# Adding x to the node rows during layer 1's sums instead of at the end of a two-layer graph network

## The chip, the cores and the metric

One core of a Trainium2 chip runs the whole kernel. Its engines are TensorE (PE; its weight loads are PEld), VectorE (DVE), ScalarE (ACT), GpSimd (POOL) and SyncE (SP). The metric is the device time of one execution in microseconds, as the median of several runs.

## The reference

There are 12500 nodes with 128 features each and 200000 edges, sorted by their target node, each with one of 8 relations. Two layers run one after the other, and the sum of their result and x is normalised:

```python
def _rgcn_conv(x, src, dst, et, basis, comp, root, bias):
    W = einsum('rb,bio->rio', comp, basis)
    xw = einsum('ni,rio->nro', x, W)
    msgs = xw[src, et]
    # per node: the mean over the edges of each relation, summed over the relations
    agg = mean.reshape(N_NODES, N_REL, HIDDEN).sum(axis=1)
    return agg + x @ root + bias

h = x
for l in range(2):
    h = relu(_rgcn_conv(h, src, dst, edge_type, basis[l], comp[l], root[l], bias[l])) + h
out = layernorm(x + h)        # over the 128 features, eps 1e-5
```

Everything is float32.

## The kernel before

Node features are kept turned: `hT` holds feature by node, 128 partitions by 12500 columns, and `aggT` the sums of the running layer in the same layout. For each layer a table `products` in memory holds the product of every node row with each of the 8 relation matrices.

*The sums of a layer.* GpSimd gathers the rows of the table that the edges need, 128 edges a tile, into a ring of 100 tiles in on-chip memory (`gather`, line 384). At most ten gathers are in flight, and SyncE passes on each group of five when it has landed and the ring slots that come next are free (`pass_on`, lines 483 to 496): a slot is free when ScalarE has weighed the tile in it. The sums go through 208 batches of 8 steps, a step being a tile or its part in one window of 128 nodes. ScalarE reads the schedule of a batch from memory into registers and scales each tile by the edges' weights (`weigh_batch`, lines 598 to 611). It waits at each half batch until TensorE has used the rows of two batches before. VectorE compares node numbers for half a batch at a time (`four_steps`, lines 994 to 1001). TensorE multiplies the weighed rows by that comparison (`scatter`, line 794), which gives each node's sum over the tile in PSUM. VectorE adds that to `aggT`, one batch later (`add_step`, line 1010). It too reads its columns from memory, once a batch (`columns`, line 1014). All engines go through the batches with `over_batches`: six unrolled, a loop of six, and the rest.

During layer 0's sums the nodes that are finished are already turned into layer 1's table, once every two batches (`new_nodes`, `multiply_slots`, `keep_slots`). During layer 1's sums nothing else runs.

*The end.* When all sums of layer 1 are there, VectorE and GpSimd take turns at chunks of 512 nodes to make the new `hT` (lines 1057, 430 and 434). TensorE turns it back to rows by a multiplication with the identity (line 829) and adds x by a second one into the same PSUM bank (line 830). For this ScalarE loads x chunk by chunk into `final_x`, which lies where `onehot` was: four chunks as soon as the last matmul of the sums is done, and one after each square root (lines 640 to 650). VectorE takes mean and variance (lines 322 and 325), ScalarE the root (line 648), VectorE the factors (lines 333 and 334), ScalarE normalises (line 658) and SyncE stores. TensorE has eight PSUM banks for this and uses one again when its chunk is normalised.

Of the kernel before, what the change touches and what calls it, by code (L numbers as in the profile page):

```python
# [10 lines left out]
P = 128  # L11
# [5 lines left out]
def build(nc, x, srcT, src_tail, etT, et_tail, dst_ends, dst, et, basis, comp, root, bias, out):  # L17
    N, H = x.shape
# [10 lines left out]
    BATCHES = -(-(TILES + WINDOWS - 1) // BATCH)  # L29
# [14 lines left out]
    CH = 512  # L44
    CHUNKS = -(-N // CH)
# [2 lines left out]
    BIG = 100000.0  # L48
    assert max(TILES, GROUPS * P) <= COUNT_BITS
    NODE_TILES = -(-N // P)  # L50
    STAGES = 6
    UNROLL = 6
    SLOT_BUFS = 3
    SPARSE = 192
    DENSE = 2
# [5 lines left out]
    SLOTS = max([WINDOWS] + [i + 1 + WINDOWS - c for i, c in enumerate(COMPLETE_AT_LEAST)])  # L61
# [25 lines left out]
    with ExitStack() as ctx:  # L87
# [3 lines left out]
        def sem(name):  # L91
            return ctx.enter_context(nc.semaphore(name))

        hT = sb("hT", [P, NODES])
# [6 lines left out]
        onehot = sb("onehot", [P, 2 * BATCH, P])  # L101
        S = sb("S", [P, 2, BATCH * P])
# [4 lines left out]
        ident = sb("ident", [P, P])  # L107
# [25 lines left out]
        NB = 8  # L133
# [4 lines left out]
        bank = [ctx.enter_context(nc.psum_tensor(f"bank{i}", [P, 512], F32)) for i in range(8)]  # L138
# [5 lines left out]
        a = 0  # L144
# [43 lines left out]
        pair_in = aggT[:, 0:GROUPS * 2 * R].rearrange("p (b t s) -> p b t s", b=GROUPS, t=2)  # L188
        assert GROUPS * 2 * R <= N - 2 * COLS
        pad_row = rows[0:1, SPAN + 3:SPAN + 5, 0:R - TAIL]  # L190
        final_x = onehot[:, :, :].rearrange("p (a b) o -> p a (b o)", a=4)

        iota_done, const_done = sem("iota_done"), sem("const_done")
        cleared = sem("cleared")
# [15 lines left out]
        rel_made, table_turned, table_kept = sem("rel_made"), sem("table_turned"), sem("table_kept")  # L210
        v_made, ln_ready, ln_done = sem("v_made"), sem("ln_ready"), sem("ln_done")
        var_ready, std_ready = sem("var_ready"), sem("std_ready")
        x_again = [sem(f"x_again{k}") for k in range(4)]
        out_done = [sem(f"out_done{k}") for k in range(4)]

        class Layer:
# [15 lines left out]
        layers = [Layer(n) for n in range(LAYERS)]  # L232

        def move_rows(eng, dram, sbuf, c, to_dram, done):

            whole = width(c) // P * P
            for lo, n, w in ((0, P, whole), (whole, width(c) - whole, width(c) - whole)):
                if w:
                    d = dram[c * CH + lo:c * CH + lo + w, :].rearrange("(t p) f -> p t f", p=n)
                    s = sbuf[0:n, lo:lo + w // n * H].rearrange("p (t f) -> p t f", f=H)  # L240
                    eng.dma_start(*((d, s) if to_dram else (s, d))).then_inc(done, 16)
# [7 lines left out]
        def stores(k, upto=CHUNKS):  # L249

            return sum(moves(c) for c in range(k, upto, 4))

        def over_batches(eng, body, slots_of=None):

            for b in range(UNROLL):
                body(b, b, b >= 2)
                if slots_of and b % 2:
                    slots_of(b, b // 2, 1)
            turns = (SPARSE if slots_of else BATCHES) // UNROLL
            with eng.Fori(1, turns) as i:  # L260
                for u in range(UNROLL):
                    body(i * UNROLL + u, u, True)
                    if slots_of and u % 2:
                        slots_of(i * UNROLL + u, i * SLOT_BUFS + u // 2, 1, (u // 2, i))
            for b in range(turns * UNROLL, BATCHES):
                body(b, b % UNROLL, True)
                if slots_of:
                    slots_of(b, slot_batch.index(b), DENSE)

        def last_slots(slots_of):  # L270

# [28 lines left out]
        def tile_nodes_of(i):  # L300
            return slice(i * P, min(N, i * P + P))
# [228 lines left out]
        def _(act):  # L530
# [67 lines left out]
            def weigh_batch(L, b, u, late):  # L598

                _, v = nc.values_load_multi_w_load_instructions(  # L600
                    step_tile[bass.ds(b * BATCH, BATCH), :].rearrange("(a s) c -> a (s c)", a=1),
                    engines=[mybir.EngineType.Activation], min_val=0, max_val=(RING - 1) * P,
                    skip_runtime_bounds_check_because=TRUE_BY_SCHEDULE)
                for k in range(BATCH):
                    if k % 4 == 0:
                        act.wait_ge(L.landed, v[2 * (k + 3)] & COUNT_BITS)
                        act.nop(nofuse=True)
                        if late:
                            act.wait_ge(L.scattered, 2 * (b - 2) + k // 4 + 1)
                    s.activation(rows[0:R, u % 2 * BATCH + k, :], ring[0:R, bass.ds(v[2 * k + 1], P)], ACT.Copy,  # L610
                                 scale=relnorm[0:R, 1, bass.ds(b * BATCH + k, 1)]).then_inc(L.weighted, 1)
# [25 lines left out]
            for j in range(SLOTS, SLOTS + SLOT_BUFS):  # L637
                act.wait_ge(layers[1].stored[j % SLOT_BUFS], 16 * (j // SLOT_BUFS))
                act.sem_inc(slot_landed, 1)
            over_batches(act, lambda b, u, late: weigh_batch(layers[1], b, u, late))  # L640

            act.wait_ge(layers[1].scattered, 2 * BATCHES)
            for c in range(4):
                move_rows(act, x, final_x[:, c], c, False, x_again[c])
            def deviation(c):
                q, m = c % NB, len(parts(c))
                act.wait_ge(var_ready, c + 1)
                s.activation(rstd[:, q, 0, 0:m], moments[:, q, 0:m, 1], ACT.Sqrt, bias=epsc[:]).then_inc(std_ready, 1)
                if c + 4 < CHUNKS:
                    move_rows(act, x, final_x[:, c % 4], c + 4, False, x_again[c % 4])  # L650

            def normalise(c):
                q, o = c % NB, c % 4
# [16 lines left out]
        def _(pe):  # L670
            t = nc.tensor
# [100 lines left out]
            L = layers[0]  # L772
# [12 lines left out]
            def scatter(L, b, u):  # L785

                if not isinstance(b, int) or b >= PB:
                    pe.wait_ge(L.added, (b - PB + 1) * BATCH)
                for k in range(BATCH):
                    if k % 4 == 0:  # L790
                        pe.wait_ge(L.weighted, b * BATCH + k + 4)
                        pe.wait_ge(L.onehots, 2 * b + k // 4 + 1)
                    at = u % 2 * BATCH + k
                    last = t.matmul(bank[2 * (u % PB) + k // 4][:, k % 4 * P:(k % 4 + 1) * P], rows[0:R, at, :],  # L794
                                    onehot[0:R, at, :], start=True, stop=True)
                    if k % 4 == 3:
                        last.then_inc(L.scattered, 1)
# [20 lines left out]
            over_batches(pe, lambda b, u, late: scatter(layers[0], b, u), multiply_slots)  # L818
            last_slots(multiply_slots)
            pe.wait_ge(layers[0].added, BATCHES * BATCH)  # L820
            over_batches(pe, lambda b, u, late: scatter(layers[1], b, u))

            for c in range(CHUNKS):
                wait_made(pe, layers[1], c)
                pe.wait_ge(x_again[c % 4], 16 * stores(c % 4, c + 1))
                if c >= NB:
                    pe.wait_ge(ln_done, c - NB + 1)
                for k, n in parts(c):
                    t.matmul(bank[c % NB][0:n, k:k + H], hT[:, c * CH + k:c * CH + k + n], ident[:], start=True, stop=False)  # L829
                    last = t.matmul(bank[c % NB][0:n, k:k + H], ident[0:n, 0:n], final_x[0:n, c % 4, k:k + H],  # L830
                                    start=False, stop=True)
                last.then_inc(v_made, 1)


# [1 line left out]
        def _(dve):  # L836
            v = nc.vector
# [87 lines left out]
            for i in range(TROWS):  # L925
                w = min(SPAN, GROUPS - i) * P
# [31 lines left out]
            done, last, dummy, before_slot, moved = (slots[:, k, :] for k in range(5))  # L958
# [60 lines left out]
            def new_nodes(b, first, n, known=None):  # L1019
# [3 lines left out]
                for k in range(n):  # L1023
# [4 lines left out]
                    v.scalar_tensor_tensor(hnew[:, q], aggT[:, w], 0.0, hT[:, w], ALU.max, ALU.add)  # L1028
                    v.scalar_tensor_tensor(hT[:, w], aggT[:, w], 0.0, hT[:, w], ALU.max, ALU.add).then_inc(h_made, 1)

            AFTER = 1
            for L in layers:
                def body(b, u, late):
                    adding = not isinstance(b, int) or b >= AFTER
                    if isinstance(b, int) and b == AFTER:
                        dve.wait_ge(L.agg_ready, CHUNKS if L.n == 0 else SLOTS)
                    if adding:
                        cols = columns(b - AFTER)
                    for k in range(BATCH):
                        if k % 4 == 0:  # L1040
                            four_steps(L, b, u, k // 4, late)
                        if adding:
                            add_step(L, b - AFTER, (u - AFTER) % UNROLL, k, cols[k],
                                     isinstance(b, int) and b == AFTER and k == 0)
                over_batches(dve, body, new_nodes if L.n == 0 else None)
                for b in range(BATCHES - AFTER, BATCHES):
                    cols = columns(b)
                    for k in range(BATCH):
                        add_step(L, b, b % UNROLL, k, cols[k], False)
                dve.wait_ge(L.added, BATCHES * BATCH)  # L1050
                if L.n == 0:
                    last_slots(new_nodes)
            L = layers[1]
            for c in range(CHUNKS + 4):
                if c < CHUNKS and not by_pool(L, c):
                    w = nodes(c)
# [32 lines left out]
```

## Time and profile before

| what | value |
|---|---|
| median of 3 runs | 5999.87 us (5993.92 to 6007.15) |
| the profiled execution's own time | 6005.11 us |
| its span | 6003.2 us |
| busy in the span | PE 2324.0, PEld 1779.6, DVE 1762.2, ACT 1553.1, POOL 3019.1 us |
| gathers (line 384, without the last 126) | 3000 x 944 ns = 2831.7 us |
| matmuls of the sums (line 794) | 6656 x 413 ns |
| TensorE's granted clock | mean 0.629 of full speed |

A profile is of one execution, so sums made from it are held against its own time. Times of windows are microseconds from the span's start. An engine's busy time doesn't count instructions of its queue alone (registers, waits, branches, issues of DMAs); where the engine's next instruction waited for nothing but these, its idle time is called "issue", and in the chain such steps are named with a q (DVEq). "SPq" is SyncE's queue. "Remote" stands where the profile doesn't know the one who released a wait.

### The profile page before, as it was taken

To read this page: it belongs to the slowest core of one execution; us is meant where nothing else is said; L and a number is where in the kernel's file an instruction comes from. 1 tells how busy PE (TensorE), PEld (TensorE's weight loads), DVE (VectorE), ACT (ScalarE), POOL (GpSimd) and SP (SyncE) were. 2 spreads that over 40 slices of the span, in tenths; PEclk is the share of its full clock that TensorE was granted. 3 is DMA by queue.
4 is the path that set the end of the run, shared out by engine and by line. 5 is a ranking of instruction groups with operands and counts; after the bars stand their busy time and mean duration, and the time that the engine had idled before them with its cause. 6 is when DMAs were issued, how large, how long until landed. Compare 5 with 4: busy or idle time off the path is not lost. (4 is left out here: it accounts for less than half of the span.)

```text
span 6003.2 us, 57825 instructions
## 1 busy us (share of the span) xinstructions
PE 2324.0 (39%) x9183; PEld 1779.6 (30%) x9183; DVE 1762.2 (29%) x5048; ACT 1553.1 (26%) x4450; POOL 3019.1 (50%) x3197
## 2 busy tenths in 40 slices
PE   7733333332333332323326564333333333333336
PEld 4312222222222222222224233322332333333336
DVE  7302222222222222222223112323333233233336
ACT  5522222222222222222224343222222222222224
POOL 0445544554454555444551424666666666666652
PEclk9866666666666666666667676555555555555557
DMA  7611111111111111111112342111111111111112
GB/s 240 223 35 54 53 51 54 53 53 55 52 54 55 54 54 53 51 54 51 53 53 90 105 175 92 43 43 44 44 44 44 44 43 43 44 44 45 43 42 86
DMA packets 196120, 392.32 MB, mean 65 GB/s; under 512 B 66394, under 2 KB 106378, under 8 KB 196050
## 3 DMA queue, kind: packets, MB, share of 16 engines
q0 software_dynamic: 101584, 209.20, 13.3%
q10 hardware_dynamic: 55060, 118.79, 5.1%
q1 hardware_dynamic: 39406, 63.57, 3.1%
q8 instruction: 22, 0.36, 0.0%
q14 instruction: 48, 0.39, 0.0%
HBM read 225.40 MB, written 165.93 MB: 65 GB/s over the span
## 5 line engine op out<-in xcount | busy, mean ns | idle before, releaser
L384 POOL DMA_INDIRECT ring<-products,idx x3000 | 2831.7, 944 | 2562.4 <-SPq L496 1477.8
L794 PE MATMUL bank<-onehot,rows 128*128 128x128 f32 x6656 | 1541.0, 413 | 3348.0 <-ACT rows L610 1770.9
L794 PEld LDWEIGHTS bank<-onehot,rows 128*128 128x128 f32 x6656 | 1366.0, 308 | 3518.3 <-issue 2266.7
L610 ACT ACTIVATE rows<-ring,relnorm 128x128 f32 x3328 | 1031.5, 388 | 2415.3 <-remote 1113.6
L1010 DVE TENSOR_TENSOR aggT<-aggT,bank 128x128 f32 x3328 | 951.1, 286 | 2279.4 <-issue 1083.2
L1000 DVE TENSOR_TENSOR onehot<-bank,relnorm 128x512 f32<-128x512 f32 x832 | 572.8, 689 | 1270.0 <-issue 1208.3
L809 PE MATMUL bank<-W,hnew 128*128 128x512 f32 x808 | 432.7, 659 | 143.3 <-issue 97.6
L624 ACT ACTIVATE S<-bank 128x512 f32<-128x512 f32 x270 | 153.9, 596 | 1160.7 <-remote 1055.3
L809 PEld LDWEIGHTS bank<-W,hnew 128*128 128x128 f32 x808 | 151.1, 210 | 282.5 <-issue 241.0
L624 ACT ACTIVATE third<-bank 128x512 f32<-128x512 f32 x134 | 76.0, 596 | 584.2 <-remote 546.5
L1028 DVE SCALAR_TENSOR_TENSOR hnew<-aggT,hT 128x128 f32 x202 | 58.9, 292 | 444.5 <-issue 308.8
L704 PE MATMUL bank<-W,hT 128*128 128x512 f32 x392 | 174.0, 599 | 7.0 <-ACT ring L565 6.1
L384 POOL DMA_INDIRECT ring<-products,idx_rest x126 | 119.0, 944 | 104.3 <-SPq L496 65.3
L565 ACT ACTIVATE ring<-bank 128x512 f32<-128x512 f32 x196 | 116.1, 597 | 61.6 <-PE bank L704 46.1
L813 PEld LDWEIGHTS bank<-hnew,rootW 128*128 128x128 f32 x404 | 78.3, 196 | 132.7 <-issue 128.4
L704 PEld LDWEIGHTS bank<-W,hT 128*128 128x128 f32 x392 | 73.5, 192 | 93.9 <-issue 86.5
L813 PE MATMUL bank<-hnew,rootW 128*128 128x128 f32 x404 | 81.5, 285 | 24.9 <-issue 22.2
L691 PE MATMUL bank<-onehot,relnorm 128*128 128x128 f32 x256 | 50.2, 351 | 97.1 <-issue 82.9
L627 ACT ACTIVATE aggT<-bank,biasT 128x128 f32 x202 | 74.2, 367 | 39.5 <-remote 38.8
L691 PEld LDWEIGHTS bank<-onehot,relnorm 128*128 128x128 f32 x256 | 42.9, 237 | 104.3 <-issue 92.8
L544 ACT ACTIVATE relnorm<-ident,rows 128x128 f32<-128x128 f32 x128 | 42.7, 396 | 120.0 <-remote 67.1
L430 POOL TENSOR_SCALAR aggT<-aggT 128x512 f32<-128x512 f32 x12 | 19.2, 1598 | 94.0 <-DVE aggT L1010 94.0
(150 smaller groups left out, 633.4 us busy)
## 6 DMA issues: line engine op xcount, KB each, us to landing
products<-S ACTq DMA_DIRECT2D x135, 512.0 KB
products<-ring SPq DMA_DIRECT2D x97, 512.0 KB
ring<-products,idx POOLq DMA_INDIRECT x3000
products<-third ACTq DMA_DIRECT2D x67, 512.0 KB
S<-x ACTq DMA_DIRECT2D x24, 256.0 KB, 4.5
onehot<-x ACTq DMA_DIRECT2D x24, 256.0 KB, 3.3
out<-S SPq DMA_DIRECT2D x24, 256.0 KB, 3.0
ring<-products,idx_rest POOLq DMA_INDIRECT x126
```

Source lines behind the costliest of these rows:

```text
L384: g.indirect_dma_start(out=ring[0:R, slot * P:(slot + 1) * P], out_offset=None, in_=products[L.n], in_offset=bass.IndirectOffsetOnAxis(ap= ...
L565: s.activation(stage[0:n, i % STAGES, half * 512:(half + 1) * 512], bank[T_BANKS[j % len(T_BANKS)]][0:n, :], ACT.Copy).then_inc(L.staged, 1)
L610: s.activation(rows[0:R, u % 2 * BATCH + k, :], ring[0:R, bass.ds(v[2 * k + 1], P)], ACT.Copy, scale=relnorm[0:R, 1, bass.ds(b * BATCH + k ...
L624: s.activation(slot_stage[q][:, half * 512:(half + 1) * 512], bank[4 + half][:], ACT.Copy).then_inc(L.staged, 1)
L627: s.activation(aggT[:, bass.ds(cols[k], WIN)], bank[6][:, 0:WIN], ACT.Identity, bias=biasT[:, L.n:L.n + 1]).then_inc(L.agg_ready, 1)
L691: t.matmul(bank[4 + q % 2][:, r % 4 * H:(r % 4 + 1) * H], diag[:, n % 8], basis_sb[:, l, b, :], start=(b == 0), stop=(b == BASES - 1)).the ...
L704: t.matmul(bank[banks[j % len(banks)]][0:w.stop - w.start, :], hT[:, w], W[:, L.n, half * 512:(half + 1) * 512], start=True, stop=True).th ...
L794: last = t.matmul(bank[2 * (u % PB) + k // 4][:, k % 4 * P:(k % 4 + 1) * P], rows[0:R, at, :], onehot[0:R, at, :], start=True, stop=True)
L809: t.matmul(bank[4 + half][:], hnew[:, q], W[:, 1, half * 512:(half + 1) * 512], start=True, stop=True).then_inc(L.multiplied, 1)
L813: t.matmul(bank[6][:, 0:WIN], rootW[:, 1, :], hnew[:, q], start=True, stop=True).then_inc(L.root_made, 1)
L1000: v.tensor_tensor(onehot[0:R, at:at + 4, :], seg_psum[0:R].unsqueeze(1).to_broadcast([R, 4, P]), keys, ALU.is_equal).then_inc(L.onehots, 1)
L1010: v.tensor_tensor(to, to, bank[2 * (u % PB) + k // 4][:, k % 4 * P:(k % 4 + 1) * P], ALU.add).then_inc(L.added, 1)
```

## The change

During layer 1's sums x is loaded in tiles of 128 nodes into three buffers (`x_late`, in `S`, which isn't used in that time), one tile for every two batches, by ScalarE's queue behind the second batch of the pair. TensorE turns each tile into PSUM bank 6 ahead of the pair's second batch. VectorE adds it to `hT` behind the pair's second batch. ScalarE asks for a tile three pairs ahead, when the tile that was in the buffer has been turned. At the end there is one matmul for each 128 nodes instead of two, and no load of x.

```diff
+    X_BUFS = 3
+    X_TURNS = (NODE_TILES - 1 - X_BUFS) // X_BUFS
...
-        final_x = onehot[:, :, :].rearrange("p (a b) o -> p a (b o)", a=4)
+        x_late = [S[:, 0, k * P:(k + 1) * P] for k in range(X_BUFS)]
...
+        def over_batches_and_x(eng, body, ahead=None, behind=None):
+
+            def turn(b, u, late, i, known=None):
+                if ahead and u % 2:
+                    ahead(i, known)
+                body(b, u, late)
+                if behind and u % 2:
+                    behind(i, known)
...
+            with eng.Fori(1, X_TURNS) as t:
+                for u in range(UNROLL):
+                    turn(t * UNROLL + u, u, True, t * X_BUFS + u // 2, (u // 2, t))
...
-            over_batches(act, lambda b, u, late: weigh_batch(layers[1], b, u, late))
+
+            def load_x(i, q):
+
+                n = H if not isinstance(i, int) else tile_nodes_of(i).stop - i * P
+                if not isinstance(i, int) or i >= X_BUFS:
+                    act.wait_ge(x_late_turned, i - (X_BUFS - 1))
+                act.dma_start(x_late[q][0:n, :], x[bass.ds(i * P, n), :]).then_inc(x_again[q], 16)
+
+            def load_next(i, known):
+                if known or i + X_BUFS < NODE_TILES:
+                    load_x(i + X_BUFS, known[0] if known else i % X_BUFS)
+
+            for i in range(X_BUFS):
+                load_x(i, i)
+            over_batches_and_x(act, lambda b, u, late: weigh_batch(layers[1], b, u, late), behind=load_next)
 
             act.wait_ge(layers[1].scattered, 2 * BATCHES)
-            for c in range(4):
-                move_rows(act, x, final_x[:, c], c, False, x_again[c])
             def deviation(c):
                 q, m = c % NB, len(parts(c))
                 act.wait_ge(var_ready, c + 1)
                 s.activation(rstd[:, q, 0, 0:m], moments[:, q, 0:m, 1], ACT.Sqrt, bias=epsc[:]).then_inc(std_ready, 1)
-                if c + 4 < CHUNKS:
-                    move_rows(act, x, final_x[:, c % 4], c + 4, False, x_again[c % 4])
...
-            over_batches(pe, lambda b, u, late: scatter(layers[1], b, u))
+            pe.wait_ge(layers[1].agg_ready, SLOTS)
+
+            def turn_late(i, known):
+
+                n = H if known else tile_nodes_of(i).stop - i * P
+                q, turn = known or (i % X_BUFS, i // X_BUFS)
+                pe.wait_ge(x_again[q], (turn + 1) * 16)
+                if known or i:
+                    pe.wait_ge(x_added, i)
+                t.transpose(bank[6][:, 0:n], x_late[q][0:n, :], ident[0:n, 0:n]).then_inc(x_late_turned, 1)
+
+            over_batches_and_x(pe, lambda b, u, late: scatter(layers[1], b, u), ahead=turn_late)
 
             for c in range(CHUNKS):
                 wait_made(pe, layers[1], c)
-                pe.wait_ge(x_again[c % 4], 16 * stores(c % 4, c + 1))
                 if c >= NB:
                     pe.wait_ge(ln_done, c - NB + 1)
                 for k, n in parts(c):
-                    t.matmul(bank[c % NB][0:n, k:k + H], hT[:, c * CH + k:c * CH + k + n], ident[:], start=True, stop=False)
-                    last = t.matmul(bank[c % NB][0:n, k:k + H], ident[0:n, 0:n], final_x[0:n, c % 4, k:k + H],
-                                    start=False, stop=True)
+                    last = t.matmul(bank[c % NB][0:n, k:k + H], hT[:, c * CH + k:c * CH + k + n], ident[:], start=True, stop=True)
                 last.then_inc(v_made, 1)
...
+            def add_x(i, known):
+
+                n = H if known else tile_nodes_of(i).stop - i * P
+                dve.wait_ge(x_late_turned, i + 1)
+                w = bass.ds(i * P, n)
+                v.tensor_tensor(hT[:, w], hT[:, w], bank[6][:, 0:n], ALU.add).then_inc(x_added, 1)
...
-                over_batches(dve, body, new_nodes if L.n == 0 else None)
+                if L.n == 0:
+                    over_batches(dve, body, new_nodes)
+                else:
+                    over_batches_and_x(dve, body, behind=add_x)
```

## Rows read from the trace of the kernel before

**Rows 1.** Stages: window, length, PE, PEld, DVE, ACT, POOL busy, clock, DMA, GB/s

```profile
4500.00:5500.00 1000.00, 356.67 (x1406) 306.71 (x1404) 304.00 (x876) 219.88 (x700) 625.80 (x664) 0.53 0.17 44
5877.20:5917.40 40.20, 22.82 (x98) 19.48 (x98) 20.44 (x61) 15.36 (x50) 0.00 (x0) 0.63 0.00 0
5942.40:6003.20 60.80, 48.16 (x392) 46.24 (x392) 48.17 (x260) 41.56 (x123) 34.30 (x24) 0.92 0.70 201
```

**Rows 2.** Groups, 3900 to 5700 us: busy, mean ns; idle before, releasers

```profile
L384 POOL DMA_INDIRECT ring<-products,idx x1195 | 1127.3, 943 | 674.1 <-issue 376.4 <-SPq L496 295.7 <-remote 2.0
L794 PE MATMUL bank<-onehot,rows 128*128 128x128 f32 x2532 | 644.2, 435 | 1160.2 <-DVE onehot L1000 900.9 <-issue 248.2 <-ACT rows L610 10.9
...
L610 ACT ACTIVATE rows<-ring,relnorm 128x128 f32 x1271 | 399.4, 389 | 1402.9 <-remote 911.8 <-issue 303.2 <-PE bank L794 187.5
L1010 DVE TENSOR_TENSOR aggT<-aggT,bank 128x128 f32 x1267 | 361.7, 285 | 698.1 <-issue 530.1 <-remote 55.0 <-DVE aggT L1010 9.8
```

**Rows 3.** Waits, 3900 to 5700 us: who for whom, us in total, times, longest

```profile
ACT rows L610 <- remote: 911.8, 91, 16.9
...
POOL ring L384 <- SPq L496: 295.7, 74, 8.5
...
DVE aggT L1010 <- remote: 55.0, 23, 7.8
DVE onehot L1000 <- remote: 14.6, 5, 7.5
...
DVE aggT L1010 <- PE bank L794: 8.5, 4, 3.5
```

**Rows 4.** Timeline inside layer 1's sums: start, length, engine, instruction, idle before

```profile
4503.46 0.29 DVE L1010 TENSOR_TENSOR aggT<-aggT,bank 128x128 f32 x1 [1.81 <-issue]
...
4505.60 0.29 DVE L1010 TENSOR_TENSOR aggT<-aggT,bank 128x128 f32 x1 [1.85 <-issue]
...
4517.49 1.53 DVE L1010 TENSOR_TENSOR aggT<-aggT,bank 128x128 f32 x4
...
4517.98 0.94 POOL L384 DMA_INDIRECT ring<-products,idx  x1 [5.87 <-SPq L496]
```

**Rows 5.** Chain that ended last, gathers in flight: start, length, step

```profile
5839.89 0.70 issue
5840.59 0.70 DVEq L1000
```

**Rows 6.** The same chain after the last gather

```profile
5884.38 0.05 DVEq L1010
...
5884.76 1.01 DVEq L1014
...
5885.90 1.19 DVEq L1014
```

**Rows 7.** Waits at the end, 5942 to 6003 us

```profile
DVE W L322 <- PE bank L830: 4.9, 5, 2.8
```

**Rows 8.** Groups of the end, 5942.4 to 6003.2 us

```profile
L830 PE MATMUL bank<-onehot,ident 128*128 128x128 f32 x196 | 38.8, 281 | 0.0
```

**Rows 9.** Timeline of the first two chunks of the end

```profile
5943.15 0.80 PE L829 MATMUL bank<-ident,hT 128*128 128x128 f32 x2 [4.50 <-DVE hT L1057]
...
5946.92 0.89 DVE L322 BATCH_NORM_STATS2 W<-bank 128x6 f32<-128x128 f32 x4 [2.81 <-PE bank L830]
...
5947.19 0.49 PE L829 MATMUL bank<-ident,hT 128*128 128x128 f32 x2 [0.31 <-POOL hT L434]
...
5949.28 0.89 DVE L322 BATCH_NORM_STATS2 W<-bank 128x6 f32<-128x128 f32 x4 [1.06 <-PE bank L830]
```

**Rows 10.** Instructions of line 241: ns min, median, max, first and last start

```profile
L241 ACTq DMA_DIRECT2D onehot<-x x26: 374/375/698, 5938.7 to 5989.7; - x26
```

**Rows 11.** Groups of layer 0's sums, 1500 to 2300 us

```profile
L610 ACT ACTIVATE rows<-ring,relnorm 128x128 f32 x464 | 141.8, 387 | 186.1 <-issue 181.1 <-SPq L496 5.0
```

**Rows 12.** DMA issues, page's part 6: count, KB, us to landing

```profile
onehot<-x ACTq DMA_DIRECT2D x24, 256.0 KB, 3.3
```

More of the change, by code:

```diff
@@ L50, in build @@
     NODE_TILES = -(-N // P)
+    X_BUFS = 3
+    X_TURNS = (NODE_TILES - 1 - X_BUFS) // X_BUFS
     STAGES = 6
     UNROLL = 6
+    assert UNROLL == 2 * X_BUFS and 2 * NODE_TILES <= BATCHES
     SLOT_BUFS = 3
@@ L212, in build @@
         var_ready, std_ready = sem("var_ready"), sem("std_ready")
-        x_again = [sem(f"x_again{k}") for k in range(4)]
+        x_again = [sem(f"x_again{k}") for k in range(X_BUFS)]
+        x_late_turned, x_added = sem("x_late_turned"), sem("x_added")
         out_done = [sem(f"out_done{k}") for k in range(4)]
@@ L268, in over_batches @@
                     slots_of(b, slot_batch.index(b), DENSE)
+        def over_batches_and_x(eng, body, ahead=None, behind=None):
[5 more added lines that the diff above has]
+                    behind(i, known)
+            for b in range(UNROLL):
+                turn(b, b, b >= 2, b // 2)
+            with eng.Fori(1, X_TURNS) as t:
+                for u in range(UNROLL):
+                    turn(t * UNROLL + u, u, True, t * X_BUFS + u // 2, (u // 2, t))
+            for b in range(X_TURNS * UNROLL, BATCHES):
+                if b // 2 < NODE_TILES:
+                    turn(b, b % UNROLL, True, b // 2)
+                else:
+                    body(b, b % UNROLL, True)
         def last_slots(slots_of):
@@ L1044, in body @@
                                      isinstance(b, int) and b == AFTER and k == 0)
-                over_batches(dve, body, new_nodes if L.n == 0 else None)
+                if L.n == 0:
+                    over_batches(dve, body, new_nodes)
+                else:
+                    over_batches_and_x(dve, body, behind=add_x)
                 for b in range(BATCHES - AFTER, BATCHES):
```

## Prediction

> **What bounds the kernel now.** I read the stages first. The change touches two of them: layer 1's sums (about 3640 to 5942 us) and the end, the last 60.8 us [rows 1]. In the sums the gathers on GpSimd are the busiest engine, 625.8 us of a 1000 us stretch, and no engine is full; so the next question is what stops whom. The groups of the steady stretch 3900 to 5700 [rows 2] give the pace: ScalarE weighs 1271 tiles, that is 158.9 batches of eight, in 1800 us: 11.3 us a batch, 22.7 us a pair of batches. GpSimd needs 0.943 + 0.30 us a gather, 1195 x 1.243 = 1485 us of the 1800; the rest is mostly one kind of wait, 295.7 us in 74 waits for SyncE's release of a ring slot [rows 3]: 4.0 us every 16 gathers. A slot comes free when ScalarE has weighed its tile.
>
> VectorE is the interesting one. It waits for others 55.0 + 14.6 + 8.5 us in 1800 [rows 3], under 5%, yet it is busy only 30% of the time [rows 1]. Its idle time is called "issue", 530.1 us ahead of the adds alone [rows 2]. The timeline shows how: two adds that follow each other at 4503.46 and 4505.60 are 2.14 us apart [rows 4], where four adds in a quick stretch take 1.53 us [rows 4]. The chain shows the inside: while gathers are in flight each step of VectorE's queue takes 0.70 us [rows 5]; after the last gather the same steps take 0.05 us [rows 6]. What makes the steps slow the trace doesn't say, but a batch without gathers takes 40.2 / 6 = 6.7 us [rows 1] (61 instructions, ten a batch), against 11.3 with them. So the sums run at the pace at which VectorE's and ScalarE's queues get through their instructions, slowed by the gathers; GpSimd stops for 4 us when the ring is full, and in that time the queues are quick. An instruction more on these queues is therefore not free, though the engines look idle.
>
> The end is bound by VectorE too: 48.2 of 60.8 us [rows 1], and of its pauses only 4.9 us are for TensorE [rows 7].
>
> **The change, part by part.** *End, TensorE.* 98 matmuls against the identity go (196 records, 38.8 us [rows 8]) with their weight loads. TensorE was busy 48.2 us of the 60.8, but beside VectorE; only what VectorE waited for comes back. The first wait is 2.81 us, for eight matmuls from 5943.15 to 5946.9; half of them gone saves about 1.9 us. The second is 1.06 us behind a chunk that GpSimd hands over; half its 2.1 us of matmuls saves 1.0 [rows 9]. The other three waits are 4.9 - 2.8 - 1.1 = 1.0 us together; I take 0.7. *End, ScalarE.* 22 loads of x go from its queue between the square roots (26 in all, 0.375 us each to issue [rows 10]), 8.3 us beside VectorE's work; the last ten normalisations may end about 1 us earlier. Sum of the end: -4.6 us; bounds 0 (all of it was hidden) and 4.9 + 2 = -7 us. If TensorE's granted clock (0.92 at the end [rows 1]) fell to the lower level because it works less, half the matmuls at half the clock would take what all of them take now: no loss.
>
> *Sums, VectorE.* Once per pair of batches, 98 times, it gets a wait for the turned tile, an address and one 128x128 add from PSUM. The add itself (0.286 us [rows 2]) runs under the register loads that open the next batch (1.01 and 1.19 us in two steps [rows 6]); what the queue must spend is two or three steps. Bounds: 0.10 us (two steps of 0.05 us [rows 6]), or 0.41 us if the add is paid like one more add in a quick group ((1.53 - 0.29) / 3 [rows 4]), or 2.1 us if it always falls in the slow time [rows 4]. In between lies the mean: a batch of 11.3 us less 2.2 us of loads over ten instructions, 0.9 us. I take 0.30 us, near the quick rows: the slow time hangs on gathers in flight, whose number doesn't change, so what is added to the program is mostly done in the quick time that follows. 98 x 0.30 = +29 us; bounds 98 x 0.10 = +10 and 98 x 0.9 = +88 us (98 x 2.1 = 206 us only if every one is slow). The wait itself should end early: the tile is turned right behind the first batch of the pair, and the adds of that batch, which VectorE does before, wait for the same matmuls.
>
> *Sums, ScalarE.* 98 loads of 64 KB move here, each with a wait, an address and an issue: about 0.4 us by the issue's 0.375 us [rows 10], 98 x 0.4 = 39 us on the queue. They are hidden under ScalarE's idle time, 911.8 us in 91 stops of 10 us [rows 3]; without that cover it is those 39 us. The wait (until the tile three back is turned) has queued behind it the next batch's schedule loads and so the weighing that frees ring slots; that is a rival below. A counting of its own agrees in size with VectorE's term: four steps more on some 52 a pair is 8%, 8% more stops of the ring is 7 x 4.0 us = 28 us. I don't add the two; they are the same time seen from two queues.
>
> *Sums, TensorE.* 98 turns of two passes, 0.435 us each [rows 2], 85 us beside 1160 us in which it is idle; it waits for x (asked for three pairs ahead, some 68 us, where such loads took 3.3 us [rows 12]) and for VectorE's add of the tile before, which is further back than the adds the next batch waits for anyway. Nothing. *DMA.* 6.4 MB more in a stage whose DMA engines are busy 0.17 [rows 1]. Nothing.
>
> Sum: +29 - 4.6 = +24.4 us. The profiled execution took 6005.11 us (span 6003.2), 5.2 above the median 5999.87 of the three runs; 6005.1 + 24.4 = 6029.5 there, and 6024 as a median. A measurement of this kernel tells about 0.2%, 12 us, from no change.
>
> **The rivals.** (A) The added steps vanish under the register loads and the ring's waits, and only the end is left: 5999.9 - 4.6 = 5995 us, the same within 0.2%. For it speaks that every engine has idle time; against it that VectorE hardly waits for anyone. The Trainium skill ("Runtime: NRT & Kernel Launch", Instruction fetch mechanics) says that fetching is hidden because a sequencer dispatches more slowly than its blocks arrive, and by that rule only the issue would be paid. That would be this rival or the low bound; the steps of 0.70 us [rows 5] say that something else than a fixed issue is paid here.
> (B) ScalarE's new wait takes over. Now it fetches the next batch's schedule before it waits for the matmuls; behind the new wait that comes after, and the ring's release with it. If half of the 98 pairs then leave GpSimd dry for 2 us, it is +98 us: 6122 us. It decides once the ring's 74 waits become longer than 4.0 us or more than one a pair.
> (C) The additions are paid at VectorE's mean, 0.9 us: 5999.9 + 88 - 4.6 = 6083 us. Layer 0, where each pair carries much more beside the sums (slots of nodes, root products, stores), took 800 / (464 / 16) = 27.6 us a pair [rows 11], 4.9 us more; it shows that work of this kind isn't free there.
> (D) Faster: the same wait as in B holds GpSimd back in short gaps, and VectorE, quick in each gap, gains more than it loses. At 1 us a pair that is -98 us: 5926 us with the forecast's other terms. It decides only if VectorE's batches go below 11.3 us.
>
> **How the numbers follow.** Forecast 0.50 (6024; own range 6003 to 6050), A 0.20, B 0.12, C 0.12, D 0.06. Slower is the forecast nearly whole (its low bound of 10 us less the end is the same) with B and C: 0.73. Same: A and the forecast's low edge: 0.20. Faster: D and a little of A: 0.07. The range leaves out B and D: from A's 5995 less its unknown 3 us to C's 6083: 5992 to 6085.
>
> **What would show it.** Right: the end at about 56 us, where no wait of VectorE for TensorE is longer than 1 us; layer 1's steady pair at 23.0 us instead of 22.7; ring waits near 4 us, some seven more; VectorE's new add with little idle time ahead put down to TensorE. Wrong: pairs at 22.7 us (A); ring waits of 6 us, or ScalarE idle behind TensorE at the new wait (B); idle time of 0.9 us ahead of the added adds (C); pairs below 22.5 us (D). An end that is shorter by more than 7 us would mean that loads or TensorE held it in a way these rows don't show.

## The result and the profile after

| | before | after |
|---|---|---|
| median | 6006.01 us of 10 runs | 6093.20 us of 9 runs |
| ratio | | 1.0144 [1.0123, 1.0165] |
| the profiled execution's own time | 6005.11 us | 6108.88 us |
| its span | 6003.2 us | 6107.0 us |

The kernel became slower by 1.4%, some 86 us, where 24 were forecast. (Chips differ: the kernel before has medians of 5998 to 6044 us in the studies below. Every ratio is to the kernel before on the same chip.) The profiled execution of after lies 15.7 us above its median, so its rows show 104 us of loss where the medians show 87.

The first view is the stage windows of after (columns as in [rows 1]), one inside layer 1's sums and the end.

```profile
4500.00:5500.00 1000.00, 346.49 (x1390) 295.05 (x1388) 303.40 (x886) 223.50 (x678) 600.62 (x637) 0.54 0.17 45
6047.80:6107.00 59.20, 30.48 (x196) 28.14 (x196) 47.54 (x260) 42.61 (x124) 33.68 (x24) 0.79 0.38 109
```

The same 1000 us hold 637 gathers instead of 664; the end is 1.6 us shorter [rows 1]. So nearly all was lost in the sums. Where, is closed by one row for each kernel, the last 126 gathers of the gathers' line with their first and last start; before, and then after:

```profile
L384 POOL DMA_INDIRECT ring<-products,idx_rest x126: 938/944/1049, 3078.4 to 5847.5; - x126
```

```profile
L408 POOL DMA_INDIRECT ring<-products,idx_rest x126: 939/944/949, 3081.0 to 5969.1; - x126
```

The last gather starts 121.6 us later; 2.6 of that stood already at the first gather of this row, which belongs to layer 0. From the last one to the end of the sums it is 94.9 us before (to 5942.4) and 78.7 after (to 6047.8): 16.2 come back. With the end's 1.6 that is 121.6 - 16.2 - 1.6 = 103.8 us, the whole difference of the spans.

The groups of the steady stretch 3900 to 5700 us of after:

```profile
L408 POOL DMA_INDIRECT ring<-products,idx x1130 | 1066.0, 943 | 734.9 <-issue 367.4 <-SPq L520 364.1 <-remote 3.4
...
L634 ACT ACTIVATE rows<-ring,relnorm 128x128 f32 x1200 | 397.3, 391 | 1401.1 <-issue 1143.9 <-PE bank L828 203.2 <-remote 46.8
...
L864 PE MATMUL bank<-ident,S 128*128 128x128 f32 x75 | 30.1, 401 | 0.0
...
L1078 DVE TENSOR_TENSOR hT<-hT,bank 128x128 f32 x75 | 21.6, 288 | 48.9 <-issue 48.9
```

ScalarE weighs 1200 tiles, 75 pairs of batches: 24.0 us a pair, where 22.7 were [rows 2]. GpSimd's row divides that. Before it is 1271 / 16 = 79.4 pairs: 14.2 us of gathers, 4.7 of issue and 295.7 / 79.4 = 3.7 of ring waits [rows 2, 3]. Now it is 14.2, 4.9 and 364.1 / 75 = 4.9. Of the 1.3 us more in a pair 1.1 are waits for ring slots. ScalarE's idle time is as long as before, 1401 us, but it has changed its name: "remote", 911.8 us before, is 46.8, and "issue" is 1143.9.

The waits of the same stretch of after (columns as in [rows 3]):

```profile
ACT rows L634 <- issue: 1143.9, 381, 20.1
...
POOL ring L408 <- SPq L520: 364.1, 58, 11.1
ACT rows L634 <- PE bank L828: 203.2, 27, 19.4
DVE hT L1078 <- issue: 48.9, 24, 3.2
```

58 ring waits of 6.3 us stand where 74 of 4.0 stood [rows 3], the longest 11.1 us instead of 8.5. The same row over all of layer 1's sums, before (3600 to 5942 us) and after (3600 to 6048 us), the 146 us ahead of the first tiles included:

```profile
POOL ring L384 <- SPq L496: 513.8, 90, 146.3
```

```profile
POOL ring L408 <- SPq L520: 619.2, 74, 147.5
```

These waits grow by 105.4 us, about as much as the span. One of them, in the timeline of after (lines in between left out):

```profile
4544.80 0.42 PE L864 MATMUL bank<-ident,S 128*128 128x128 f32 x1
...
4546.06 0.34 ACTq L670 DMA_DIRECT2D S<-x  x1
...
4550.11 2.15 ACT L634 ACTIVATE rows<-ring,relnorm 128x128 f32 x7 [11.00 <-issue]
...
4551.66 0.94 POOL L408 DMA_INDIRECT ring<-products,idx  x1 [9.46 <-SPq L520]
```

TensorE turns a tile of x; ScalarE, which waited for that, issues its next load of x at 4546.06; four microseconds later it weighs the first tile of the next batch; 1.55 us after that GpSimd gathers again, having stood for 9.46 us. Most of the four microseconds are the register loads of the schedule, on line 624, 3900 to 5700 us of after (ns min, median, max):

```profile
L624 ACTq TENSOR_LOAD <-step_tile_ptr x149: 6/1046/1416, 3901.4 to 5689.0; - x149
...
L624 ACTq TENSOR_LOAD <-step_tile x149: 6/1929/2257, 3903.5 to 5690.3; - x149
```

1.05 + 1.93 us, about 3.0. In the kernel before they take as long, but the wait for TensorE stands behind them. One read of it and the next weighing:

```profile
L600 ACTq TENSOR_LOAD <-step_tile_ptr x1: 1037/1037/1037, 4497.6 to 4497.6; - x1
...
L600 ACTq TENSOR_LOAD <-step_tile x1: 2168/2168/2168, 4498.9 to 4498.9; - x1
```

```profile
4515.45 2.45 ACT L610 ACTIVATE rows<-ring,relnorm 128x128 f32 x8 [16.95 <-remote]
```

The read is over at 4501.0, and ScalarE goes on waiting for 14 us. Behind the new wait a read begins only when the wait is over.

### The profile page after: what moved, and what is told of

Its sections match the earlier page's. It is cut to its first block and busy times, and to the rows that moved or that the text cites. A ratio compares the mean times of both kernels' runs of the same rounds, so it can differ in the third digit from the quotient of the medians.

```text
span 6107.0 us, 57954 instructions
## 1 busy us (share of the span) xinstructions
PE 2305.1 (38%) x9085; PEld 1756.6 (29%) x9085; DVE 1786.0 (29%) x5146; ACT 1577.1 (26%) x4450; POOL 3018.3 (49%) x3197
## 5 line engine op out<-in xcount | busy, mean ns | idle before, releaser
L828 PE MATMUL bank<-onehot,rows 128*128 128x128 f32 x6656 | 1523.7, 409 | 3452.2 <-ACT rows L634 1815.8
L634 ACT ACTIVATE rows<-ring,relnorm 128x128 f32 x3328 | 1055.8, 389 | 2495.6 <-issue 2090.8
```

## The experiments

Two theories were put against each other first. W: ScalarE's new wait is the loss, because work that frees ring slots is queued behind it. The other: the added instructions cost what they cost on the queues of ScalarE and VectorE, wherever they stand.

**The same instructions, the wait one batch later.** In after, the load of x goes behind the first batch of the next pair.

```diff
+                if behind_next and u % 2 == 0 and (known or i):
+                    behind_next(i - 1, known and ((known[0] - 1) % X_BUFS, known[1]))
...
-            over_batches_and_x(act, lambda b, u, late: weigh_batch(layers[1], b, u, late), behind=load_next)
+            over_batches_and_x(act, lambda b, u, late: weigh_batch(layers[1], b, u, late), behind_next=load_next)
```

> The changed kernel, but ScalarE asks for the next tile of x one batch later, behind the first batch of the next pair. By then the tile it waits for has been turned, because ScalarE's own wait for the matmuls two batches back covers it; the number of instructions on every queue stays the same. Theory W (ScalarE's wait for the turned tile holds back the next batch's schedule and with it the ring): most of the 87 us comes back, 6010 to 6035 us, and the ring's waits in layer 1 go from 7 us back towards 4 us. Theory Q (the added instructions on the queues cost, wherever they stand): 6080 to 6100 us, the ring's waits stay near 7 us.

Measured: 6037.36 us beside 6036.13, ratio 1.0007 [0.9998, 1.0017]. All the instructions of the change are there, and the loss is gone. Waits of 3900 to 5700 us, and the timeline around one load:

```profile
ACT rows L636 <- remote: 745.1, 90, 15.6
...
POOL ring L410 <- SPq L522: 340.0, 73, 6.8
```

```profile
4550.55 1.57 ACT L636 ACTIVATE rows<-ring,relnorm 128x128 f32 x5 [2.96 <-PE bank L830]
...
4552.00 0.34 ACTq L672 DMA_DIRECT2D S<-x  x1
4552.03 0.97 ACT L636 ACTIVATE rows<-ring,relnorm 128x128 f32 x3
```

73 ring waits of 4.7 us, none over 6.8. Their sum, 340.0 us, isn't down to the 295.7 of before [rows 3], but on this chip the kernel before takes 30 us longer too, and there is no trace of it from there. The length of one wait tells this kernel from after. The load is issued while ScalarE's engine still weighs, so its wait held nothing up here.

**The wait alone.** In the kernel before, ScalarE waits behind each second batch of layer 1 until the pair's first batch is summed. No x, no load, no add.

```diff
+            def weigh_and_wait(b, u, late):
+                weigh_batch(layers[1], b, u, late)
+                if u % 2:
+                    act.wait_ge(layers[1].scattered, 2 * b)
+                    act.nop(nofuse=True)
```

> The kernel before, with nothing of the change but a wait: behind each second batch of a pair in layer 1 ScalarE waits until TensorE has finished the matmuls of the batch before, which is when the changed kernel turns its tile. No loads, no turns, no adds of x are added; the end is the old one. Theory W: nearly the whole loss, 6075 to 6100 us, ring waits near 7 us. Theory Q: within 10 us of the kernel before, 6000 to 6016 us, ring waits near 4 us.

Measured: 6112.90 beside 6036.13, 1.0123 [1.0100, 1.0146]: 74 us by the ratio, of the change's 86. Waits of 3900 to 5700 us:

```profile
ACT rows L610 <- issue: 1138.7, 335, 21.4
...
POOL ring L384 <- SPq L496: 379.0, 59, 10.8
...
ACT rows L610 <- remote: 108.0, 22, 16.4
```

It is the picture of after: 59 ring waits of 6.4 us, and ScalarE's "remote" turned into "issue". W holds.

**Is it the wait's value or its place?** Two kernels split that, both from the kernel before. The first waits behind the second batch for half of the first batch only (`2 * b - 1` in the lines above), which is what ScalarE waits for next anyway; only now it does so ahead of the schedule's loads. The second leaves the wait where it is, behind those loads, and raises its value to both halves:

```diff
-                            act.wait_ge(L.scattered, 2 * (b - 2) + k // 4 + 1)
+                            act.wait_ge(L.scattered, 2 * (b - 2) + (2 if L.n == 1 and u % 2 == 0 else k // 4 + 1))
```

> The kernel before, with a wait of ScalarE behind each second batch of a pair in layer 1 for the first half of the matmuls of the batch before. ScalarE waits for just that anyway ahead of the next batch's weighing; only now the wait stands ahead of the loads of that batch's schedule, not behind them. Theory W1 (the loss of the changed kernel is the schedule's load of 3 to 4 us, which now starts only when the wait is over): most of the loss, 0.8 to 1.3% over the kernel before of the same chip, ring waits of 6 to 8 us. Theory W2 (the loss is that ScalarE stays back until the second half too): within 0.3%.

> The kernel before, in which ScalarE, ahead of the first half of each first batch of a pair in layer 1, waits for both halves of the matmuls two batches back instead of the first half. The schedule of the batch is loaded ahead of the wait as before, and no instruction is added. Theory W1: within 0.3% of the kernel before. Theory W2: 0.8 to 1.3% over it.

Measured: 1.0051 [1.0032, 1.0070] for the same value in the earlier place, and 1.0005 [0.9994, 1.0016] for the higher value in the old place. The second is as W1 had it; the first fits neither forecast, as it lies between them. So waiting for both halves costs nothing that can be told, so long as the schedule is read by then; the place, with the wait and the empty instruction added there, costs 0.5%, and place and value together 1.2%. The ring waits of the steady stretch, first of the earlier place, then of the higher value:

```profile
POOL ring L384 <- SPq L496: 341.0, 72, 10.7
```

```profile
POOL ring L384 <- SPq L496: 330.4, 71, 8.8
```

Their sums hardly differ, and 4.7 us is the mean of both, so these waits don't show where the 0.5% comes from. Nor does the longest one: 9.7 us stand in the kernel with x in layer 0 below, whose sums of layer 1 are those of before. What does show in part is the turn of ScalarE's idle time from "remote" to "issue", first in the earlier place, then with the higher value:

```profile
ACT rows L610 <- issue: 700.7, 220, 19.4
...
ACT rows L610 <- remote: 584.8, 63, 15.8
```

```profile
ACT rows L610 <- remote: 951.9, 81, 16.7
...
ACT rows L610 <- issue: 222.5, 91, 15.0
```

**A longer read.** ScalarE reads the schedules of a pair at once, 32 values instead of twice 16; once in the kernel before and once in after, where the read then stands right behind the new wait.

```diff
-                    step_tile[bass.ds(b * BATCH, BATCH), :].rearrange("(a s) c -> a (s c)", a=1),
+                if L.n == 0 or u % 2 == 0:
...
+                        step_tile[bass.ds(b * BATCH, (1 + L.n) * BATCH), :].rearrange("(a s) c -> a (s c)", a=1),
...
+                    second[:] = v[2 * BATCH:]
+                else:
+                    v = list(second)
```

> The kernel before, in which ScalarE in layer 1 reads the schedules of a pair of batches at once, ahead of the first: one address and one read of 32 values instead of two of 16, and none ahead of the second batch. If ScalarE's schedule reads pace the sums already in the kernel before: 0.5 to 1.5% faster. If they are covered there, because ScalarE is ahead and its reads run while it would wait anyway (theory W1 as the experiments on the wait stand): within 0.3%.

> The changed kernel with the same reading of ScalarE's schedules once a pair: it stands right behind ScalarE's new wait, but the second batch of the pair needs no read any more. Theory W1 (what the wait costs is the read that can start only behind it): less is late behind each wait over the pair, so the loss falls from 1.4% to between 0.3 and 0.9% over the kernel before. If the wait costs by itself, or the number of instructions does: it stays at 1.2 to 1.5%.

Measured: 1.0036 [1.0023, 1.0050] and 1.0196 [1.0166, 1.0227]; both came out slower than expected. Fewer loads in all, and yet a loss. In the second kernel the line of the schedule, the timeline of two of its stops on ScalarE, and the ring waits show what is longer:

```profile
L627 ACTq TENSOR_LOAD <-step_tile_ptr x74: 1038/1103/1387, 3905.8 to 5691.7; - x74
...
L627 ACTq TENSOR_LOAD <-step_tile x74: 3643/3814/4067, 3907.1 to 5693.1; - x74
```

```profile
4524.92 0.34 ACTq L676 DMA_DIRECT2D S<-x  x1
4531.02 4.78 ACT L640 ACTIVATE rows<-ring,relnorm 128x128 f32 x16 [8.48 <-issue]
4547.07 0.34 ACTq L676 DMA_DIRECT2D S<-x  x1
4552.92 4.78 ACT L640 ACTIVATE rows<-ring,relnorm 128x128 f32 x16 [17.12 <-issue]
```

```profile
POOL ring L408 <- SPq L520: 408.1, 59, 13.5
```

From the load of x to the next weighing it is now 5.9 to 6.1 us instead of 4.1, the read 1.10 + 3.81 = 4.9 us instead of 3.0, and the ring waits are 6.9 us instead of 6.3. So the cost may go by how long a read stands between the end of a wait and the first tile that frees a slot, and not by how much ScalarE reads; but this is not shown. The longer read costs 0.36% without the new wait too, and the change's 1.44% with it makes 1.80%, inside the interval of the second kernel: the two costs may simply add up. Why the longer read costs by itself is open.

**The other parts, one at a time.** Each is added to the kernel before, in layer 1's sums, and its result isn't used: 97 loads of x on ScalarE's queue, which wait for their own landings only; one add of 128x128 from PSUM a pair on VectorE; one turn a pair on TensorE. There are 104 pairs, so the last two come 104 times, 98 times in the change.

```diff
+                act.wait_ge(x_spare[q], turn * 16)
+                act.dma_start(x_late[q][:, :], x[bass.ds(i * P, P), :]).then_inc(x_spare[q], 16)
...
+                        dve.wait_ge(L.scattered, 2 * b)
+                        v.tensor_tensor(S[:, 0, u // 2 * P:(u // 2 + 1) * P], hT[:, bass.ds(b * 32, P)], bank[6][:, 0:P], ALU.add).then_inc(spare_added, 1)
...
+                    t.transpose(bank[6][:, 0:P], S[:, 0, u // 2 * P:(u // 2 + 1) * P], ident[:, :])
```

> The kernel before, with the 98 loads of x tiles on ScalarE's queue behind each pair of batches, each waiting only for the load before it into the same buffer, which landed long ago. The loaded rows are not used; the end is the old one. Theory W: within 12 us of the kernel before, 6000 to 6018 us, as the wait never holds. Theory Q with ScalarE as the queue that counts: 6040 to 6095 us, and ScalarE's steps of 0.70 us grow in number as in the changed kernel (659 against 174).

> The kernel before, with one 128x128 add from PSUM on VectorE behind each pair of batches of layer 1, with a wait that is always over by then, as in the changed kernel. The sum goes to a buffer that nothing reads; the end is the old one. Theory Q as forecast (0.30 us a pair): 6030 to 6040 us. Theory Q at VectorE's mean of 0.9 us a pair: 6090 us. Theory W: VectorE's add costs little, 6005 to 6020 us.

> The kernel before, with one turn of a 128x128 tile by TensorE ahead of each second batch of a pair in layer 1, out of a buffer that lies still and into PSUM bank 6, which nothing reads; no waits with it. Both theories: TensorE has more than 1100 of 1800 us without work here, so within 0.2% of the kernel before of the same chip.

Measured: 1.0010 [0.9998, 1.0021], 1.0021 [1.0009, 1.0032] and 1.0003 [0.9990, 1.0017]. Only VectorE's add can be told from nothing: 13 us, 0.12 us each. Its group in that kernel, 3900 to 5700 us:

```profile
L1050 DVE TENSOR_TENSOR S<-hT,bank 128x128 f32<-128x128 f32 x78 | 22.5, 288 | 64.2 <-issue 54.3 <-remote 9.4 <-DVE aggT L1011 0.5
```

64.2 us of idle time lie ahead of 78 such adds, 0.8 us each, more than six times what an add costs. Idle time called "issue" ahead of an instruction is no price of that instruction.

**The end alone.** The kernel before without the second matmul and without the loads of x at the end; x is left out of the sum.

```diff
-                    t.matmul(bank[c % NB][0:n, k:k + H], hT[:, c * CH + k:c * CH + k + n], ident[:], start=True, stop=False)
-                    last = t.matmul(bank[c % NB][0:n, k:k + H], ident[0:n, 0:n], final_x[0:n, c % 4, k:k + H],
-                                    start=False, stop=True)
+                    last = t.matmul(bank[c % NB][0:n, k:k + H], hT[:, c * CH + k:c * CH + k + n], ident[:], start=True, stop=True)
```

> The kernel before without the second matmul of the end and without the loads of x for it; x is left out of the sum, so this is the time of the change's end alone. By the forecast 4.6 us faster (0 to 7); by the changed kernel's profile, whose end took 59.3 against 60.8 us, 1.5 us faster: 0.0 to 0.1% faster.

Measured: 6044.19 beside 6044.41, 1.0001 [0.9992, 1.0010]. The stage itself lasts 59.35 us in its profile (from 5973.95 to 6033.3), 1.45 less than before [rows 1]. The time can't tell that from nothing; the forecast of -4.6 us lies at the interval's lowest edge.

**Is there a better version?** x can be kept when layer 0 makes its nodes, with no load of x later on and one matmul at the end; and VectorE can read the columns of two batches at once in layer 1.

```diff
-                    v.scalar_tensor_tensor(hnew[:, q], aggT[:, w], 0.0, hT[:, w], ALU.max, ALU.add)
-                    v.scalar_tensor_tensor(hT[:, w], aggT[:, w], 0.0, hT[:, w], ALU.max, ALU.add).then_inc(h_made, 1)
+                    v.scalar_tensor_tensor(hnew[:, q], aggT[:, w], 0.0, hT[:, w], ALU.max, ALU.add).then_inc(h_made, 1)
+                    dve.wait_ge(h_made, j + 1)
+                    v.tensor_tensor(hT[:, w], hnew[:, q], hT[:, w], ALU.add)
...
-                        cols = columns(b - AFTER)
+                        elif u % 2:
+                            loaded[:] = columns(b - AFTER, 2 * BATCH)
+                            cols = loaded[:BATCH]
+                        else:
+                            cols = loaded[BATCH:]
```

> x is already on the chip in layer 0: it is the node rows themselves. When layer 0's nodes are made, the copy that is kept for the end becomes new rows + x (one add of the new rows to the old ones, behind a wait of VectorE for the new rows), while layer 1's table is made from the new rows as before. No load of x, no second matmul at the end, nothing added to layer 1. Theory W and theory Q agree: layer 0 is not paced by VectorE alone, so its added wait (under 0.4 us a pair, 39 us on VectorE in all) is mostly hidden, the end gains 1.5 to 5 us: between 0.3% faster and 0.2% slower than the kernel before.

> The kernel before, in which VectorE in layer 1 reads the columns of two batches at once: one pair of register loads (address and 16 values) instead of two pairs (8 values each). That takes about 1 us of queue time out of each pair of batches. VectorE paces the sums as the forecast had it (its time is passed on): 104 x 1.0 us, up to 100 us faster, 1.0 to 1.7%. By the price that the added adds showed (13 us for some 0.3 us a pair, under a half of it passed on): 40 to 50 us, 0.6 to 0.8% faster. If the loads are hidden (ScalarE's queue paces): within 0.2%.

> The same with x taken over in layer 0 and the short end (the kernel that kept new rows + x). The short end gained nothing that could be told apart alone, so as the kernel with the paired columns alone, to 0.2%; where VectorE's queue paces the end as well, up to 5 us more.

> The kernel before with both: ScalarE's schedules and VectorE's columns read once a pair. If one queue hides the other's gain (VectorE's columns alone gave 0.2%): more than the sum of the two, 1% or more faster. If not: the sum of the two, 0.2 to 0.5% faster.

Measured: x in layer 0 0.9993 [0.9984, 1.0002]; the columns in pairs 5985.63 beside 5997.97, 0.9981 [0.9971, 0.9992]; both together 0.9987 [0.9975, 0.9998]; the columns with the schedules in pairs 0.9992 [0.9977, 1.0007], less than either forecast had. The columns in pairs are a little faster than both kernels of this change. On line 1014, from 3900 to 5700 us of that kernel, a pair now costs

```profile
L1014 DVEq TENSOR_LOAD <-step_col_ptr x79: 3/1111/1436, 3918.9 to 5692.9; - x79
...
L1014 DVEq TENSOR_LOAD <-step_col x79: 4/2041/2356, 3920.2 to 5694.2; - x79
```

1.11 + 2.04 = 3.15 us instead of twice 1.01 + 1.19, 1.25 us less by the steps of [rows 6]. Of 104 x 1.25 = 130 us on VectorE's queue the kernel gave back some 11. So VectorE's queue doesn't set the pace alone.

## Why the prediction was wrong, step by step

*"They are hidden under ScalarE's idle time"*, the step on ScalarE's 98 loads, failed, and it is most of the loss: the loads were hidden (1.0010 by themselves), the wait ahead of them was not (1.0123 by itself). The 911.8 us of idle time [rows 3] that were to cover it come, in the order of the queue, behind the schedule's read, not ahead of it. The loads hid in these pauses; the wait pushed the read out of them. Rival B had this mechanism, with a chance of 0.12, a price of 98 us and its own marker, ring waits of 6 us; 6.3 came, and the wait alone cost 74 us. I had priced it and passed it by: I named the schedule's read as what the wait pushes back, but never set its length, 3.0 us, beside the ring's mean wait of 4.0 us. B's other marker, idle time behind TensorE at the new wait, hardly appeared: only 68.9 us in 10 waits of ScalarE are put down to the turn. As the wait belongs to an instruction of the queue, the DMA's issue, the rest is counted as "issue" ahead of the next weighing (11.00 us at 4550.11 above).

*"I take 0.30 us"*, VectorE's term, was mis-sized: the adds alone cost 13 us [5, 19], 0.12 us each or some 12 us for the change's 98, instead of 29. The low bound, 0.10 us a pair from the steps of 0.05 us [rows 6], 98 x 0.10 = 10 us, was near it. The rule that was rival A's, that only an instruction's issue is paid since fetching is hidden (the Trainium skill, "Runtime: NRT & Kernel Launch", Instruction fetch mechanics), comes to that low bound, as an estimate. The measured 13 agrees with it.

The 0.70 us steps [rows 5], on which I argued against the low bound, don't say what an added instruction costs. They aren't the rule while gathers are in flight either, as I read them from two steps. The register step ahead of each add, 3900 to 5700 us of the kernel before (ns min, median, max):

```profile
L1010 DVEq FUSED_REGOPS  x1267: 1/46/1394, 3901.0 to 5699.8; - x181
```

The median is 0.046 us, as after the last gather, though GpSimd gathers in most of this stretch; 196 of these steps last 0.55 us or more.

*The count of ring stops, 8% more, "the same time seen from two queues"*, was wrong in kind (and its 52 steps a pair stand in none of the rows): there are fewer stops a pair, 58 / 75 = 0.77 instead of 74 / 79.4 = 0.93, and each is longer.

*The end, -4.6 us*, came out at -1.6 in the profile and at nothing in the time. Two rows of the end's timeline in after, each with the matmuls ahead of it, show the term that failed:

```profile
6048.53 2.08 PE L873 MATMUL bank<-ident,hT 128*128 128x128 f32 x8 [4.58 <-DVE hT L1109]
6050.65 0.89 DVE L346 BATCH_NORM_STATS2 W<-bank 128x6 f32<-128x128 f32 x4 [1.16 <-PE bank L873]
...
6052.57 3.78 PE L873 MATMUL bank<-ident,hT 128*128 128x128 f32 x16 [1.96 <-POOL hT L458]
...
6054.68 0.89 DVE L346 BATCH_NORM_STATS2 W<-bank 128x6 f32<-128x128 f32 x4 [2.73 <-PE bank L873]
```

VectorE's first wait fell from 2.81 [rows 9] to 1.16 us, by 1.65 where 1.9 were forecast. The second rose from 1.06 to 2.73. GpSimd hands its first chunk over at the same time, 4.8 us after the sums' end in both kernels, and the half of the matmuls then takes what all took: 2.1 us from the first of them to VectorE's start (5947.19 to 5949.28 before, 6052.57 to 6054.68 now). These two stretches, before and then after (columns as in [rows 1], the clock is the third number from the end):

```profile
5947.10:5949.30 2.20, 2.11 (x18) 2.11 (x19) 1.11 (x9) 0.30 (x1) 2.20 (x3) 1.00 0.00 0
```

```profile
6052.50:6054.70 2.20, 2.13 (x10) 2.13 (x11) 0.02 (x1) 1.11 (x2) 2.20 (x3) 0.50 0.00 0
```

The granted clock was 1.00 for the second chunk, its level of 2.4 GHz, and is 0.50 now, the level of 1.2 GHz; a pass takes twice as long. Before, TensorE came to it from twice as many matmuls and a pause of 0.31 us [rows 9]; now the pause is 1.96 us. Over the whole end the clock is 0.79 instead of 0.92. That case stood in the prediction as a "no loss"; here it took the gain of the second chunk. VectorE waits 3.9 us in all, from this row of the waits after 6047 us:

```profile
DVE W L346 <- PE bank L873: 3.9, 2, 2.7
```

against 4.9 [rows 7]; the forecast left 1.3 (less 1.9, 1.0 and 0.7).

*TensorE and the DMA engines at nothing* held: a turn a pair costs 1.0003, the matmuls of x have no idle time ahead, and the DMA share is 0.17 as before. *Slower* held too, but for a reason that the forecast had set at zero.

What the parts cost alone, 74 + 13 + 6 + 2 + 0 = 95 us, fits the 86 measured; but all of them without the wait's place (the first experiment) cost 4 us [-1, 10], less than the 21 of the small parts together. Why the small parts don't add up stays open; their intervals are wide enough for part of it. (Microseconds here are ratios times the median of before on the same chip.) Open as well is what makes some of the queues' steps 0.70 us long.

Open is also how much of the loss runs by the late read itself. ScalarE's own queue steps (register operations, moves, waits, branches) grow slower with the wait too. Those of 0.55 us and more add up, from 3900 to 5700 us, to 109 us before, 390 in after and 350 with the wait alone, but to 239 with the loads alone, 201 with the load one batch later and 188 in the kernel of the end alone, whose sums are those of before. The wait is the cause of the loss; no run separates these two ways by which it may work.

## What to carry to other kernels

Before a wait is put on a queue, list what stands behind it up to the first instruction that frees something for another engine, and try to move the wait behind that; one batch later made this one free. Idle time of an engine covers added work only if that work may run early; here the reads of registers lost their cover. Idle time named "issue" ahead of an instruction is neither its price nor free room.

## What was unexpected

- A register load's length goes with its values: 1.19 us for 8 [rows 6], 1.93 for 16, 3.81 for 32, about 0.12 us a value at the longer sizes, behind an address that takes 1.0 to 1.1 us. The Trainium skill ("Runtime: NRT & Kernel Launch", Instruction fetch mechanics) puts it at some 200 ns a register even in bulk, an estimate of 3.2 us for 16; the rows here say 1.93.
- Halving TensorE's work at the end left its second chunk as late as before, as TensorE's granted clock over it was 0.50 instead of 1.00.
- VectorE's queue, which waits for others in under 5% of the time [rows 3], gave back less than a tenth of what was taken off it (11 of 130 us).
